# Loops, a row-wise fetch and half-height matmuls in the two attention cores of a five-part model

## The chip, the core and the metric

The kernel runs on one core of a Trainium2 chip. The core has five engines with instruction streams of their own: TensorE (PE in the profile, with its weight loads as PEld), VectorE (DVE), ScalarE (ACT), GpSimd (POOL) and SyncE (SP, which here only issues DMAs). Sixteen DMA engines move data between the core's on-chip memory (SBUF) and DRAM; TensorE writes to PSUM, from which the vector and scalar engines read. The metric is the time of one execution on the device in microseconds.

## The reference

An input of 8 sequences of 512 tokens with 128 features passes through: single-head attention with a post layer norm; a 16-head causal attention (head size 8) and an 8-expert top-2 feed-forward; a 16-head attention with relative positions; and a low-rank feed-forward with GELU. The change touches the two 16-head attentions:

```python
# causal: softmax over keys of masked q.k / sqrt(8), times v, 16 heads of 8 features
scores = einsum('bqhd,bkhd->bhqk', q, k);  scores = where(mask, -inf, scores)
ctx = einsum('bhqk,bkhd->bqhd', softmax(scores / sqrt(8)), v)
# relative: content term plus position term, the latter shifted by one column more in each row
AC = einsum('bihd,bjhd->bhij', q + u_bias, k)
BD = rel_shift(einsum('bihd,jhd->bhij', q + v_bias, r))
ctx = einsum('bhij,bjhd->bihd', softmax((AC + BD) * 8 ** -0.5), v)
```

## The kernel before

The program is a row of phases, each a block in which the five engines run their own streams and meet only through semaphores: `phase_attention`, `phase_project`, `phase_causal`, `phase_merge`, `phase_experts`, `phase_project`, `phase_relative`, `phase_merge`, `phase_last`. Tensors pass from one phase to the next through DRAM. The tiles of a phase carry its letter: a_, b_, c_ (causal), m_, e_, d_, r_ (relative), n_, f_.

**Causal and relative** work on 32 items, an item being one sequence and a group of four heads. A query or key vector of 8 float32 numbers is held as six bfloat16 pieces, so that one product contracts over 48 partitions. In `phase_causal` each engine runs `step` 32 times, written out by a Python loop in `steps` (L759): there is no branch in it.

**The relative phase** is the longest. For item n it has 16 tiles of 128 queries by 512 keys (four heads by four blocks of queries; u counts them):
- The *content* tile (L2013) is one matmul of `qu` and `k` into `ps_ac`, 128x512.
- The *wide* tiles (L2004) are the position term before the shift. Each is 32 queries against a window of positions, in two parts where the window crosses a border, packed side by side into the PSUM banks `ps_wide`; ScalarE copies each bank to `wide` (L2083) and, after half an item, sends `wide` to a DRAM tensor, `skew` (L2088). SyncE fetches it back with a row pitch one element shorter (`fetch`, L1917), which makes the shift; it lands in `shifted`.
- VectorE adds content and `shifted` and takes the row maximum (L2138), then subtracts it (L2146). TensorE turns the tile with four transposes (`turn_tile`, L2020), ScalarE takes exponentials (L2104), and TensorE multiplies them with the values and a column of ones (`value_head`, L2033, once per head). ScalarE copies the sums to `osb` (L2094) and SyncE stores them.

In TensorE's `step` the order for each u is: content tile of u+2, transposes of u, one bank (two at u = 7 and 15) of the wide tiles of item n+2, and at every fourth u a head's value matmuls. At u = 14 the content tile is the first of item n+1, and it first waits for that item's `qu` and `k` (`loaded`).

`qv` has one buffer for each of two items, and `r` stands on partitions 0 to 47 and on 64 to 111. An item uses one half, but the matmuls of before take all 128 partitions, the others holding zeros: VectorE clears `qv`, `r`, `qu` and `k` at the phase's start (L2151), and SyncE's first loads wait for that (`pad_set`).

SyncE's `step` for item n issues in order: values `v9` of n+1; the stores of n-1; the second half of `fetch` for n+1; the first half for n+2; `qu` and `k` of n+2, which wait until all content tiles of n are done (L1940); `qv` of n+4. ScalarE issues the sends.

`eng.Fori` (used by other phases) is a loop on the engine itself: a register counts, and a compare-and-branch goes back. Waits inside it that depend on the counter need register arithmetic first.

Of the kernel before, what the change touches and what calls it, by code (L numbers as in the profile page):

```python
# [6 lines left out]
BF16 = mybir.dt.bfloat16  # L7
# [6 lines left out]
P = 128  # L14
NB = 8
L = 512
# [3 lines left out]
G = 4  # L20
# [649 lines left out]
def phase_causal(nc, sems, qk_stacks, v9_in, mask_in, ident_in, ctx_out):  # L670
# [25 lines left out]
    with ExitStack() as ctx:  # L696
# [62 lines left out]
        def steps(step, eng):  # L759
            for n in range(NI):  # L760
                step(n // SLOTS, n % SLOTS, min(SLOTS, NI - 1 - n))
# [1062 lines left out]
def phase_relative(nc, sems, qu_stacks, qv_stacks, k_stacks, v9_in, r_stack, ident_in, skew_dram, ctx_out):  # L1824
# [5 lines left out]

# [8 lines left out]
    with ExitStack() as ctx:  # L1839
# [12 lines left out]
        qv = sb("qv", [P, 2, G, L + 2], BF16)  # L1852
# [4 lines left out]
        shifted = sb("shifted", [P, 2, TG * W])  # L1857
# [11 lines left out]
        v_loaded = [sem("v_loaded0"), sem("v_loaded1")]  # L1869
# [18 lines left out]
        def steps(step, eng):  # L1888

            for n in range(NI):  # L1890
                step(n // STEP, n % STEP, n == 0, min(4, NI - 1 - n))
# [6 lines left out]
        def _(sp):  # L1898
# [4 lines left out]

            def load_values(it, j):
                sp.dma_start(v9[:, j % 2, :, :], v9_in.rearrange("b p t (g v) -> b g p t v", g=NG)[it, j])\
                    .then_inc(v_loaded[j % 2], 16)

            def load_queries(it, j):
                at = ROWS * (j % 2)
                sp.dma_start(qv[at:at + SK, j % 2, :, 0:L], qv_stacks.rearrange("b r (g h) t -> b g r h t", h=G)[it, j])\  # L1910
                    .then_inc(qv_loaded[j % 2], 16)

            def fetch(it, j, c):
# [3 lines left out]
                sp.dma_start(shifted[:, j % 2, HT * W * c:HT * W * (c + 1) - Q],  # L1917
                             bass.AP(tensor=src.tensor, offset=src.offset + P - 1, ap=[[CW - 1, P], [1, HT * W - Q]]))\
# [5 lines left out]
            def step(it, j, first, left):  # L1924
                n = STEP * it + j
                if left >= 1:
                    sp.wait_ge(head_done, G * n + 2)
                    load_values(*after(it, j, 1))
# [9 lines left out]
                if left >= 2:  # L1938
                    sp.wait_ge(ac_ps, TG * (n + 1))
                    load(*after(it, j, 2))  # L1940
# [10 lines left out]
            sp.wait_ge(pad_set, 1)  # L1951
            load_queries(0, 0)
            load_queries(0, 1)
            sp.wait_ge(pad_set, 2)
# [4 lines left out]
            sp.wait_ge(pad_set, 4)  # L1959
            load(0, 0)  # L1960
            load_values(0, 0)
# [5 lines left out]
            load(0, 1)  # L1967
# [5 lines left out]
            for s in range(2):  # L1973
                sp.wait_ge(loaded[s], 32 * (NI // 2))
                sp.wait_ge(v_loaded[s], 16 * (NI // 2))
# [8 lines left out]
        def _(pe):  # L1984
            def wide_bank(n, g, s, c, bk):
# [30 lines left out]
            def turn_tile(n, s, u):  # L2016
                pe.wait_ge(s_ready, TG * n + u + 1)
                pe.wait_ge(exp_done, TG * n + u + 1)
                for j in range(NT):
                    last = pe.transpose(ps_keys[u % 2][:, j * P:(j + 1) * P],  # L2020
                                        shifted[:, s, W * u + j * P:W * u + (j + 1) * P], ident[:, :])
# [241 lines left out]
```

## Time and profile before

| | us |
|---|---|
| median of 3 runs | 2060.17 |
| lowest and highest | 2052.69, 2061.3 |
| the profiled execution | 2060.17 |
| its span, first to last instruction | 2058.6 |

The profiled execution is the median run; 1.6 us of its time lie outside the span. The page gives each engine's busy time, the span in 40 slices of 51.5 us, the DMA queues (q1 is SyncE's, q10 ScalarE's, q0 GpSimd's, q8 and q14 carry instructions), and groups of instructions by source line with what ended the idle time before them. Queries of the trace give the same for stretches of time. The causal phase lies at about 235 to 545 us, the relative phase at 1047 to 1940 us.

### The profile page before, as it was taken

To read this page: it belongs to the slowest core of one execution; us is meant where nothing else is said; L and a number is where in the kernel's file an instruction comes from. 1 tells how busy PE (TensorE), PEld (TensorE's weight loads), DVE (VectorE), ACT (ScalarE), POOL (GpSimd) and SP (SyncE) were. 2 spreads that over 40 slices of the span, in tenths; PEclk is the share of its full clock that TensorE was granted. 3 is DMA by queue.
4 is the path that set the end of the run, shared out by engine and by line. 5 is a ranking of instruction groups with operands and counts; after the bars stand their busy time and mean duration, and the time that the engine had idled before them with its cause. 6 is when DMAs were issued, how large, how long until landed. Compare 5 with 4: busy or idle time off the path is not lost. (4 is left out here: it accounts for less than half of the span.)

```text
span 2058.6 us, 49422 instructions
## 1 busy us (share of the span) xinstructions
PE 1542.1 (75%) x19079; PEld 972.4 (47%) x19079; DVE 1280.6 (62%) x3055; ACT 1040.3 (51%) x1996; POOL 345.7 (17%) x677
## 2 busy tenths in 40 slices
PE   6534277777539999995525888898899897888747
PEld 3212144444326666662213555555566555555423
DVE  6943677777156676663313677676777676777636
ACT  4433066667333322323424677676777675776333
POOL 4433145555240000002200000000000000000023
PEclk8867599999769999997767999999999999999869
DMA  2148222222352122114879999999999999999522
GB/s 72 42 136 269 57 54 67 67 66 48 97 173 85 57 83 87 57 62 136 266 182 361 351 381 375 383 377 378 392 379 380 370 337 371 366 378 373 153 63 62
DMA packets 132551, 431.76 MB, mean 210 GB/s; under 512 B 37296, under 2 KB 85328, under 8 KB 114736
## 3 DMA queue, kind: packets, MB, share of 16 engines
q1 hardware_dynamic: 108512, 248.86, 36.0%
q10 hardware_dynamic: 13104, 150.80, 18.4%
q0 software_dynamic: 10720, 29.11, 5.5%
q8 instruction: 150, 2.46, 0.5%
q14 instruction: 65, 0.53, 0.1%
HBM read 225.41 MB, written 203.03 MB: 208 GB/s over the span
## 5 line engine op out<-in xcount | busy, mean ns | idle before, releaser
L2138 DVE CUSTOM_DVE_ANT_0 r_shifted<-r_ps_ac,r_shifted 128x512 f32<-128x512 f32 x512 | 351.9, 687 | 270.3 <-PE r_ps_ac L2013 228.4
L2104 ACT ACTIVATE r_probs<-r_ps_keys 128x512 f32<-128x512 f32 x512 | 309.8, 605 | 218.8 <-PE r_ps_keys L2020 195.4
L2083 ACT ACTIVATE r_wide<-r_ps_wide 128x512 f32<-128x512 f32 (+1 forms) x576 | 329.9, 591 | 92.0 <-PE r_ps_wide L2004 91.6
L2020 PE MATMUL r_ps_keys<-r_ident,r_shifted 128*128 128x128 f32 x2048 | 323.6, 282 | 15.9 <-issue 9.3
L2020 PEld LDWEIGHTS r_ps_keys<-r_ident,r_shifted 128*128 128x128 f32 x2048 | 265.3, 146 | 63.4 <-issue 22.5
L2004 PE MATMUL r_ps_wide<-r_r,r_qv 128*32 128x96 bf16 (+12 forms) x6144 | 235.6, 254 | 66.1 <-issue 51.2
L2146 DVE TENSOR_SCALAR r_shifted<-r_shifted,r_mx 128x512 f32<-128x512 f32 x512 | 249.2, 487 | 18.3
L912 ACT ACTIVATE c_probs<-c_ps_keys 128x512 f32<-128x512 f32 (+1 forms) x384 | 174.2, 531 | 141.6 <-PE c_ps_keys L838 141.5
L2013 PE MATMUL r_ps_ac<-r_k,r_qu 128*128 128x512 bf16 x512 | 206.6, 404 | 27.2 <-DMA r_k<-stack 22.4
L2004 PEld LDWEIGHTS r_ps_wide<-r_r,r_qv 128*32 128x32 bf16 x6144 | 104.0, 97 | 166.3 <-issue 165.6
L1474 ACT ACTIVATE e_silu<-e_ps_a 128x1024 f32<-128x1024 f32 x64 | 65.7, 1027 | 216.1 <-PE e_ps_a L1407 216.0
L2033 PE MATMUL r_ps_out<-r_probs,r_v 128*9 128x128 f32 x4096 | 145.4, 276 | 23.5 <-issue 21.9
L975 DVE TENSOR_REDUCE c_mx_off<-c_ps_rows 128x2 f32<-128x768 f32 (+2 forms) x192 | 120.7, 685 | 53.3 <-PE c_ps_rows L809 53.3
L1121 POOL MEMSET n_zeros<- 128x4 f32 x1 | 0.1, 102 | 899.9 <-POOLq L1839 899.9
L1547 DVE TENSOR_TENSOR e_gu<-e_silu,e_ps_b 128x1024 f32<-128x1024 f32 x64 | 78.1, 1221 | 94.8 <-PE e_ps_b L1407 94.8
L1407 PE MATMUL e_ps_a<-e_hT_half,e_w_half 128*128 128x512 f32 x384 | 125.7, 463 | 4.3 <-DVE e_w_half L1602 4.3
L943 POOL TENSOR_SCALAR_AFFINE_SELECT c_probs<-c_probs 128x256 f32<-128x256 f32 x256 | 98.1, 407 | 151.4 <-ACT c_probs L912 151.2
L2033 PEld LDWEIGHTS r_ps_out<-r_probs,r_v 128*9 128x9 f32 x4096 | 105.9, 92 | 35.6 <-issue 29.3
L1422 PE MATMUL e_ps_o<-e_weighed,e_w 128*128 128x512 f32 x256 | 120.5, 594 | 0.0
L809 PE MATMUL c_ps_rows<-c_qk 48*128 48x128 bf16 (+2 forms) x896 | 75.1, 253 | 53.4 <-DVE c_mx_off L975 43.8
L2013 PEld LDWEIGHTS r_ps_ac<-r_k,r_qu 128*128 128x128 bf16 x512 | 49.2, 96 | 124.0 <-issue 72.9
L838 PE MATMUL c_ps_keys<-c_qk 50*128 50x512 bf16 (+3 forms) x512 | 91.6, 307 | 20.2 <-ACT c_probs L912 20.2
(216 smaller groups left out, 2104.1 us busy)
## 6 DMA issues: line engine op xcount, KB each, us to landing
skew<-r_wide ACTq DMA_DIRECT2D x64, 2224.0 KB, 13.8
r_shifted<-skew SPq DMA_DIRECT2D x64, 2160.0 KB, 14.9
e_weight_all<-weights SPq DMA_DIRECT2D x8, 2048.0 KB, 7.7
c_qk<-qk_stacks POOLq DMA_DIRECT2D x64, 192.0 KB, 3.8
stack<-d_part SPq DMA_DIRECT2D x96, 128.0 KB, 2.6
qk_stacks<-b_part SPq DMA_DIRECT2D x48, 128.0 KB, 3.5
qk_stacks<-b_part POOLq DMA_DIRECT2D x48, 128.0 KB, 3.7
stack<-d_part POOLq DMA_DIRECT2D x48, 128.0 KB, 3.6
```

The source lines that it names most:

```text
L912: act.activation(probs[:, p, e, at:at + width], ps_keys[f % BANKS][:, 0:width], ACT.Exp, scale=SCALE)\
L975: last = dve.tensor_reduce(off[:, :, NT * p + b], ps[:, :, at:at + width], AX_X, ALU.max)
L1407: last = pe.matmul(ps[:, k, :], w[a][:, e, k * P:(k + 1) * P], hT_halves[b][:, s, :], start=(i == 0), stop=(i == 2))
L1422: last = pe.matmul(ps_o[s][:, :], w3[:, e, k * P:(k + 1) * P], weighed[:, e % 4, k, :], start=(e == 0 and k == 0), stop=(e == NE - 1 and k ...
L2004: last = pe.matmul(ps[Q * a:Q * a + Q, frm - lo:to - lo], qv[:, s, h, q0 + one:q0 + one + Q], r[:, g // 2, h, at:at + to - frm], start=Tru ...
L2013: pe.matmul(ps_ac[u % 2][:, :], qu[:, s, h, b * P:(b + 1) * P], k[:, s, h, :], start=True, stop=True)\
L2020: last = pe.transpose(ps_keys[u % 2][:, j * P:(j + 1) * P], shifted[:, s, W * u + j * P:W * u + (j + 1) * P], ident[:, :])
L2033: last = pe.matmul(ps_out[Q * b:Q * b + VW, h * P:(h + 1) * P], v9[:, s, j, h * VW:(h + 1) * VW], probs[:, h % 2, j, b * P:(b + 1) * P], s ...
L2083: act.activation(wide[:, s, c, lo:hi], ps_wide[bk % BANKS][:, 0:hi - lo], ACT.Copy).then_inc(wide_sb, 1)
L2104: act.activation(probs[:, h % 2, :, b * P:(b + 1) * P], ps_keys[u % 2][:, :].rearrange("p (j i) -> p j i", j=NT), ACT.Exp, scale=SCALE).th ...
L2138: dve.tensor_tensor_reduce(out=shifted[:, s, W * u:W * u + L], in0=ps_ac[u % 2][:, :], in1=shifted[:, s, W * u:W * u + L], scale=1.0, scal ...
L2146: dve.tensor_scalar(shifted[:, s, W * u:W * u + L], shifted[:, s, W * u:W * u + L], mx[:, u:u + 1], None, ALU.subtract).then_inc(s_ready, 1)
```

## The change

Seven edits, in `phase_causal` (1) and `phase_relative` (1 to 7):

1. `steps` becomes a loop on the engine. In the causal phase its body has 8 items and it runs 3 times, with the last 8 items written out behind it; in the relative phase its body has 4 items and it runs 6 times, with 4 items written out ahead and 4 behind.
2. `qv` becomes one buffer of which each item uses its own 48 partitions, and the wide matmuls name just those (`rows`).
3. `shifted` loses the gaps between its tiles, and `fetch` reads 8 runs of 512 elements in each partition, with a step of 544, where it read one run of 4320.
4. `qu`, `k` and `v9` share one semaphore and one `load`.
5. That `load` fills item n+1's buffers at the place where the values alone were loaded; the earlier load of n+2's `qu` and `k` goes.
6. The content matmul of item n+1 thus waits for the values too, and the wait ahead of `value_head` goes.
7. Only the two last columns of `qv`, and `qu` and `k`, are cleared; `qv`, `ident` and `r` load without waiting for a clear.

```diff
@@ phase_causal
         def steps(step, eng):
-            for n in range(NI):
-                step(n // SLOTS, n % SLOTS, min(SLOTS, NI - 1 - n))
+            with eng.Fori(0, ROUNDS - 1) as it:
+                for s in range(SLOTS):
+                    step(it, s, SLOTS)
+            for s in range(SLOTS):
+                step(ROUNDS - 1, s, SLOTS - 1 - s)
@@ phase_relative
-        qv = sb("qv", [P, 2, G, L + 2], BF16)
+        qv = sb("qv", [P, G, L + 2], BF16)
-        shifted = sb("shifted", [P, 2, TG * W])
+        shifted = sb("shifted", [P, 2, TG, L])
...
-            for n in range(NI):
-                step(n // STEP, n % STEP, n == 0, min(4, NI - 1 - n))
+            for j in range(STEP):
+                step(0, j, j == 0, 4)
+            with eng.Fori(1, NB - 1) as it:
+                for j in range(STEP):
+                    step(it, j, False, 4)
+            for j in range(STEP):
+                step(NB - 1, j, False, STEP - 1 - j)
...
-
-            def load_values(it, j):
                 sp.dma_start(v9[:, j % 2, :, :], v9_in.rearrange("b p t (g v) -> b g p t v", g=NG)[it, j])\
-                    .then_inc(v_loaded[j % 2], 16)
+                    .then_inc(loaded[j % 2], 16)
...
-                sp.dma_start(shifted[:, j % 2, HT * W * c:HT * W * (c + 1) - Q],
-                             bass.AP(tensor=src.tensor, offset=src.offset + P - 1, ap=[[CW - 1, P], [1, HT * W - Q]]))\
+                sp.dma_start(shifted[:, j % 2, HT * c:HT * (c + 1), :],
+                             bass.AP(tensor=src.tensor, offset=src.offset + P - 1, ap=[[CW - 1, P], [W, HT], [1, L]]))\
...
                     sp.wait_ge(head_done, G * n + 2)
-                    load_values(*after(it, j, 1))
+                    load(*after(it, j, 1))
...
-                if left >= 2:
-                    sp.wait_ge(ac_ps, TG * (n + 1))
-                    load(*after(it, j, 2))
...
+                rows = slice(ROWS * s, ROWS * s + SK)
...
-                                                 qv[:, s, h, q0 + one:q0 + one + Q],
-                                                 r[:, g // 2, h, at:at + to - frm],
+                                                 qv[rows, h, q0 + one:q0 + one + Q],
+                                                 r[rows, g // 2, h, at:at + to - frm],
...
-                    pe.wait_ge(v_loaded[s], 16 * use)
-                    pe.sem_inc(bank_marks, 1)
...
-                            pe.wait_ge(loaded[1 - s], 32 * uses(it + (j + 1) // STEP, (j + 1) % STEP))
+                            pe.wait_ge(loaded[1 - s], 48 * uses(it + (j + 1) // STEP, (j + 1) % STEP))
...
-            for stack in (qv, r, qu, k):
+            dve.memset(qv[:, :, L:L + 2], 0.0).then_inc(pad_set, 1)
+            for stack in (qu, k):
```

SyncE's DMAs of one item in the middle of the relative phase, before (names are destination and source tiles, then the shape; `skew_0` and `skew_1` are the two halves, `stack` holds the projected queries and keys):

```order
L1905 DMA r_v<-v_1 128x4x36
L1948 DMA sums<-r_osb 9x4x128 x4
L1917 DMA r_shifted<-skew_1 128x4320
L1917 DMA r_shifted<-skew_0 128x4320
L1901 DMA r_qu<-stack 48x2048
L1901 DMA r_k<-stack 48x2048
L1910 DMA r_qv<-stack 48x4x512
```

and the same of the changed kernel, from the first items, which are written out:

```order
L1907 DMA r_qu<-stack 48x2048
L1907 DMA r_k<-stack 48x2048
L1909 DMA r_v<-v_1 128x4x36
L1949 DMA sums<-r_osb 9x4x128 x4
L1921 DMA r_shifted<-skew_1 128x8x512
L1921 DMA r_shifted<-skew_0 128x8x512
L1914 DMA r_qv<-stack 48x4x512
```

The loads of `qu` and `k` moved from behind an item's two fetches to the front of the next item's, joined to the values, and each fetch has 8 rows in a partition in place of one.

VectorE's clears at the start of the relative phase, before:

```order
L2151 MEMSET r_qv 128x2056
L2151 MEMSET r_r 128x4096
L2151 MEMSET r_qu 128x2048
L2151 MEMSET r_k 128x2048
```

and of the changed kernel:

```order
L2145 MEMSET r_qv 128x4
L2147 MEMSET r_qu 128x2048
L2147 MEMSET r_k 128x2048
```

The clear of `r` is gone and that of `qv` is four elements wide; no load but that of `qu`, `k` and `v9` stands behind one.

## Rows read from the trace of the kernel before

**Rows 1.** Page, part 2: busy tenths and DMA rate in 40 slices of the span.

```profile
PE   6534277777539999995525888898899897888747
DVE  6943677777156676663313677676777676777636
DMA  2148222222352122114879999999999999999522
GB/s 72 42 136 269 57 54 67 67 66 48 97 173 85 57 83 87 57 62 136 266 182 361 351 381 375 383 377 378 392 379 380 370 337 371 366 378 373 153 63 62
```

**Rows 2.** Stretches: from:to, length, busy us by engine (instructions), granted clock, DMA share, GB/s.

```profile
235.00:545.00 310.00, 234.06 (x4256) 143.06 (x4256) 213.79 (x352) 190.46 (x417) 152.98 (x345) 0.92 0.25 56
1095.00:1909.00 814.00, 702.29 (x12168) 460.43 (x12166) 563.29 (x1487) 556.79 (x1067) 0.00 (x0) 0.95 1.00 371
```

**Rows 3.** The copy of the sums, line 2094, once per item.

```profile
L2094 ACT ACTIVATE r_osb<-r_ps_out x32: 592/606/608, 1137.1 to 1930.4; 128x512 f32<-128x512 f32 x32
```

**Rows 4.** DMA, 1200 to 1800 us: packets, queues, issues with size and us to landing.

```profile
DMA packets 37240, 224.45 MB, mean 374 GB/s; under 512 B 15518, under 2 KB 23246, under 8 KB 25374
...
q1 hardware_dynamic: 30520, 118.28, 55.8%
q10 hardware_dynamic: 6624, 104.76, 43.3%
...
skew<-r_wide ACTq DMA_DIRECT2D x45, 2224.0 KB, 13.9
r_shifted<-skew SPq DMA_DIRECT2D x46, 2160.0 KB, 15.1
```

**Rows 5.** DMA, 560 to 594 us: stores in rows of 2 KB.

```profile
DMA packets 3186, 5.79 MB, mean 170 GB/s; under 512 B 368, under 2 KB 368, under 8 KB 3184
...
q1 hardware_dynamic: 2548, 4.63, 38.5%
```

**Rows 6.** DMA, 1935 to 1950 us: loads in rows of 2 KB on two queues.

```profile
q1 hardware_dynamic: 1229, 2.26, 54.4%
q10 hardware_dynamic: 1348, 2.07, 48.9%
```

**Rows 7.** Waits, 1150 to 1850 us: total us, times, longest us.

```profile
PEld r_ps_wide L2004 <- issue: 111.6, 449, 3.9
...
PE r_ps_ac L2013 <- DMA r_k<-stack: 20.8, 6, 5.9
```

**Rows 8.** Timeline, weight loads: start, us, engine, line, tiles, [idle before].

```profile
1524.44 0.10 PEld L2013 LDWEIGHTS r_ps_ac<-r_k,r_qu 128*128 128x128 bf16 x1 [0.22 <-issue]
...
1528.51 0.22 PEld L2004 LDWEIGHTS r_ps_wide<-r_r,r_qv 128*32 128x32 bf16 x12 [0.17 <-issue]
1528.70 0.80 PEld L2033 LDWEIGHTS r_ps_out<-r_probs,r_v 128*9 128x9 f32 x32
```

**Rows 9.** Timeline, one item: the values' issue, and the next item's first content tile.

```profile
1498.94 0.55 SPq L1905 DMA_DIRECT2D r_v<-v  x1
...
1514.76 0.10 PEld L2013 LDWEIGHTS r_ps_ac<-r_k,r_qu 128*128 128x128 bf16 x1 [0.22 <-issue]
```

**Rows 10.** Tile r_v: its loads from issue to landing.

```profile
DMA to landing us min/median/max: 10.5/14.4/21.6
```

**Rows 11.** Timeline, the start of the relative phase.

```profile
1049.24 0.84 SPq L1910 DMA_DIRECT2D r_qv<-stack  x2
1050.02 3.47 DVE L2151 MEMSET r_r<- 128x4096 f32 x1 [0.80 <-issue]
1053.91 1.61 SPq L1957 DMA_DIRECT2D r_r<-r_stack  x2
1068.56 1.73 PE L2004 MATMUL r_ps_wide<-r_r,r_qv 128*32 128x32 bf16 x36 [9.57 <-issue]
```

**Rows 12.** Waits, 1940 to 2058 us, where the last phase runs loops on the engines.

```profile
PEld f_ps_h L1738 <- issue: 14.5, 50, 0.8
```

More of the change, by code:

```diff
@@ L1868, in phase_relative @@
         loaded = [sem("loaded0"), sem("loaded1")]
-        v_loaded = [sem("v_loaded0"), sem("v_loaded1")]
         qv_loaded = [sem("qv_loaded0"), sem("qv_loaded1")]
@@ L1902, in load @@
                                  src.rearrange("b r (g h) t -> b g r h t", h=G)[it, j]).then_inc(loaded[j % 2], 16)
-            def load_values(it, j):
                 sp.dma_start(v9[:, j % 2, :, :], v9_in.rearrange("b p t (g v) -> b g p t v", g=NG)[it, j])\
-                    .then_inc(v_loaded[j % 2], 16)
+                    .then_inc(loaded[j % 2], 16)
             def load_queries(it, j):
                 at = ROWS * (j % 2)
-                sp.dma_start(qv[at:at + SK, j % 2, :, 0:L], qv_stacks.rearrange("b r (g h) t -> b g r h t", h=G)[it, j])\
+                sp.dma_start(qv[at:at + SK, :, 0:L], qv_stacks.rearrange("b r (g h) t -> b g r h t", h=G)[it, j])\
                     .then_inc(qv_loaded[j % 2], 16)
@@ L1949, in store @@
                                  osb[Q * b:Q * b + VW, :, :]).then_inc(stored, 16)
-            sp.wait_ge(pad_set, 1)
             load_queries(0, 0)
             load_queries(0, 1)
-            sp.wait_ge(pad_set, 2)
             sp.dma_start(ident[:, :], ident_in).then_inc(consts, 16)
@@ L1958, in _ @@
                              r_stack.rearrange("r (o g h) t -> g r o h t", g=2, h=G)[s]).then_inc(r_loaded, 16)
-            sp.wait_ge(pad_set, 4)
+            sp.wait_ge(pad_set, 3)
             load(0, 0)
-            load_values(0, 0)
             sp.sem_inc(stored, 64)
@@ L1966, in _ @@
             load_queries(0, 2)
-            load(0, 1)
             fetch(0, 1, 0)
@@ L1973, in _ @@
             for s in range(2):
-                sp.wait_ge(loaded[s], 32 * (NI // 2))
-                sp.wait_ge(v_loaded[s], 16 * (NI // 2))
+                sp.wait_ge(loaded[s], 48 * (NI // 2))
                 sp.wait_ge(qv_loaded[s], 16 * (NI // 2))
@@ L2020, in turn_tile, with value_head @@
                     last = pe.transpose(ps_keys[u % 2][:, j * P:(j + 1) * P],
-                                        shifted[:, s, W * u + j * P:W * u + (j + 1) * P], ident[:, :])
+                                        shifted[:, s, u, j * P:(j + 1) * P], ident[:, :])
                 last.then_inc(keys_ps, 1)
-            def value_head(n, s, h, use=None):
+            def value_head(n, s, h):
                 pe.wait_ge(exp_done, TG * n + NT * (h + 1) + 2)
                 if h == 0:
-                    pe.wait_ge(v_loaded[s], 16 * use)
-                    pe.sem_inc(bank_marks, 1)
                     pe.wait_ge(out_sb, n + 1)
@@ L2057, in step @@
                     if u % NT == 1 and u > NT:
-                        value_head(n, s, u // NT - 1, uses(it, j))
+                        value_head(n, s, u // NT - 1)
             pe.wait_ge(consts, 16)
@@ L2064, in _ @@
                     last = pe.transpose(ps[:, j * P:(j + 1) * P], ident[:, :], ident[:, :])
-            pe.wait_ge(pad_set, 4)
+            pe.wait_ge(pad_set, 3)
             pe.wait_ge(r_loaded, 32)
@@ L2071, in _ @@
                         wide_bank(n, n, n, c, bk)
-            pe.wait_ge(loaded[0], 32)
+            pe.wait_ge(loaded[0], 48)
             content_tile(0, 0, 0)
@@ L2137, in step @@
                     dve.sem_inc(marks, 1)
-                    dve.tensor_tensor_reduce(out=shifted[:, s, W * u:W * u + L], in0=ps_ac[u % 2][:, :],
-                                             in1=shifted[:, s, W * u:W * u + L], scale=1.0, scalar=LOWEST,
+                    dve.tensor_tensor_reduce(out=shifted[:, s, u, :], in0=ps_ac[u % 2][:, :],
+                                             in1=shifted[:, s, u, :], scale=1.0, scalar=LOWEST,
                                              op0=ALU.add, op1=ALU.max, accum_out=mx[:, u:u + 1])\
@@ L2145, in take_maximum @@
                 dve.wait_ge(ac_used, TG * n + u + 3)
-                dve.tensor_scalar(shifted[:, s, W * u:W * u + L], shifted[:, s, W * u:W * u + L], mx[:, u:u + 1], None,
+                dve.tensor_scalar(shifted[:, s, u, :], shifted[:, s, u, :], mx[:, u:u + 1], None,
                                   ALU.subtract).then_inc(s_ready, 1)
-            for stack in (qv, r, qu, k):
+            dve.memset(qv[:, :, L:L + 2], 0.0).then_inc(pad_set, 1)
+            for stack in (qu, k):
                 dve.memset(stack[:, :, :, :].rearrange("p s h t -> p (s h t)").bitcast(F32), 0.0)\
```

## The prediction

> **What bounds the kernel now.** I read the page's slices first [rows 1]. From slice 23 to slice 37 the DMA row stands at 9 and the rate at 337 to 392 GB/s, while VectorE is at 6 to 7 and TensorE at 7 to 9; nowhere else is DMA full for long. That is the relative phase. The stretches come next [rows 2]: from 1095 to 1909 us the DMA share is 1.00 at 371 GB/s, TensorE is busy 702 of 814 us, VectorE 563 and ScalarE 557. The sums are copied once per item, 31 intervals from 1137.1 to 1930.4 us [rows 3], so an item takes 25.6 us, of which TensorE has about 112 / 814 = 14% or 3.6 us idle. The DMA view says what fills the sixteen engines [rows 4]: in 600 us the two hardware queues take 55.8% and 43.3%, in all 99%, and nearly all bytes are the sends and fetches of the skewed scores, two of each per item.
>
> So the phase goes at the pace of the DMA engines, and TensorE's idle time is where that shows. The waits view spreads it [rows 7]: many short waits and some of up to 3.9 us for nothing but issue, and 20.8 us in 6 waits for `k`. TensorE alone, 86% busy, is close behind. The causal phase is different: DMA share 0.25, TensorE busy 234 of 310 us, VectorE 214 [rows 2], no engine full, a chain of short hand-overs.
>
> **The fetch (edit 3), the largest term.** Now a fetch is 128 runs of 4320 elements, 2160 KB = 2.21 MB; afterwards 1024 runs of 512, 2048 KB = 2.10 MB. Queue q10, nearly all sends in long runs, moves 104.76 MB in 43.3% of 600 us = 259.8 us, so 403 GB/s [rows 4]. At that rate a fetch occupies the engines for 5.5 us. For 2 KB runs I have two rows. Stores in such rows move 4.63 MB in 38.5% of 34 us = 13.1 us, 354 GB/s [rows 5], which makes 5.9 us of the new fetch. Loads on two queues at once move 4.33 MB in 103.3% of 15 us = 15.5 us, 279 GB/s [rows 6], which makes 7.5 us. If only the bytes counted it would be 5.2 us. So a fetch changes by -0.3 us (bytes alone), +0.4 or +2.0. I take +0.8, nearer to the single-queue row, because the other queue's packets in this stage are few and long (6624 packets against 30520 [rows 4]), so that most short ones have no neighbour. 62 of the 64 fetches lie in the full stretch: 62 x 0.8 = +50 us, with ends -19 and +124. Nothing hides it, since DMA is what is full.
>
> What the profile shows here is 354 GB/s for 2 KB rows against 403 for long ones [rows 4, 5]. The Trainium skill, DMA: Bandwidth & Descriptors, section Why small descriptors are slow (HBM only), puts a fixed 3 cycles or so on each packet beside one cycle per 32 bytes. By it a 2 KB run costs 67 cycles for 64, the new fetch would take an estimated 1% less than the old one with its 5% more bytes, and this term would be zero. The rows are against it, as they show 12% and not 5%; but the row is of stores, so it stays as the first rival.
>
> **The wide matmuls (edit 2).** The count stays at 192 per item and the columns too, so their own time should. What changes is the seam: a weight load of another shape of array use waits. From value matmuls (9 columns) to the content tile stand 0.22 us, from transposes to wide 0.17, but from wide to values nothing (1528.51 to 1528.70 without an idle mark) [rows 8]; both of these now use all rows and a narrow strip of columns. Afterwards one uses 48 rows and the other 128. I charge that seam 0.2 us, four times per item: 0.8 us of TensorE. Bounds 0 and 0.9.
>
> **Registers in the loops (edit 1).** Waits that depend on the counter need arithmetic. The loops of the last phase are the nearest row: 14.5 us of issue waits in 50 times before one group, 0.3 us each, at most 0.8 [rows 12]; 0.2 of it is the seam that straight code has as well [rows 8], which leaves 0.1 us. TensorE has one to three waits at each of the 16 u, some 30 in an item: 0 us if the arithmetic runs ahead of the queued matmuls, 3 us if it never does. I take 0.5. With the seam TensorE's work grows by 1.3 us per item (0 to 3.8), where it has 3.6 idle, and the item gets 1.6 us longer through the fetches: that DMA time hides it; uncovered, it would be 31 x 1.3 = 40 us. I charge +8. In the causal phase, where only the queues cover it, +3, bounds 0 and, at 0.3 us per item, 10.
>
> **The branches back (edit 1).** Five in the relative phase, two in the causal. A small loop costs below 0.8 us [rows 12]; but these bodies are long, and an instruction fetch in the full stretch has let TensorE stand for up to 3.9 us [rows 7]. At 3 us, half of it absorbed, 5 x 1.5 = +8; causal 2 x 1.5 = +3. Ends: 0 and 7 x 4 x 2 = 56, if two blocks come one after the other. The idle issue waits of several us are what the trace shows. The Trainium skill, Runtime: NRT & Kernel Launch, section Instruction fetch mechanics, says a taken branch to a page outside the window stalls for a DMA fetch of it and advises unrolling; by it each of the seven costs its fetch, which is the term charged.
>
> **The loads (edits 4 to 6).** `qu` and `k` were issued some 26 us ahead of their use and still cost 20.8 us of waiting in all [rows 7]. They now go out where the values do. In one item that is 1498.94 us, and the first content tile of the next item is at 1514.76 [rows 9]: 15.8 us, against 14.4 us to landing in the median and 21.6 at most [rows 10]. That is tight. But the new order puts them ahead of both fetches instead of behind, and takes the 384 KB of `qu` and `k` out from in front of the values. I charge 0 beyond the waits that are there; SyncE's queue holds nothing else that is needed sooner. It is the second rival.
>
> **The start (edit 7).** The loads of `r` were issued at 1053.91 behind the clear of 3.47 us and the one of `qv`; they can go right after those of `qv` and `ident`, at about 1048.6. The first wide matmul at 1068.56 waited for them [rows 11]. Saved: 5.3 us; I take -5, with 0 and -6 as ends.
>
> **Sum**, in the profiled execution: 2058.6 + 50 + 8 + 3 + 8 + 3 - 5 = 2125.6, and 1.6 outside the span: 2127 us. That execution is also the median, so nothing is to be moved.
>
> **Rivals.**
> 1. *Short runs are as cheap as long ones.* The DMA term is 0; then the rest decides: 2060 + 8 + 3 + 8 + 3 - 5 = 2077. For it: 2 KB stores are just 12% slower. Against: the two-queue row.
> 2. *The loads come late.* TensorE waits at u = 14 for `qu`, `k` and `v9` in every item. With 15.8 us of lead and, behind two more DMAs of 1 us of issue each, 16.4 us or more to landing, and up to 21.6, I put 3 us on an item; less the 21 us waited now, 31 x 3 - 21 = +72 on top of the forecast: 2199. Against: less stands in front of them.
> 3. *TensorE becomes the bound.* If the register arithmetic never runs ahead, TensorE has 3.8 us more; with a quarter of that absorbed by its idle time an item takes 25.6 + 2.8 = 28.4 us, where the fetches alone make it 27.2: 31 x 1.2 = +37 in place of the +8, and the branches in full (+11): 2167. For it: it is busy 86% now. Against: its idle time would have to be needed all the same.
> 4. *Faster.* If the DMA engines are paced by bytes, each fetch gives back 0.3 us: 62 x -0.3 = -19; loads ahead of the fetches end the waits for `k`, -21 at most, of which DMA lets perhaps a third through, -7; with the start -5 and loops hidden altogether the time is 2029 to 2040. It decides as soon as the rate with 2 KB runs stays above about 385 GB/s and the branches cost under 1 us. For it: 5% of the fetched bytes go, and DMA is at 1.00. Against: both rows of 2 KB runs are below that rate.
> 5. *The edit does nothing it says*: the relative phase keeps its 25.6 us per item because TensorE's idle absorbs all: 2060 within 8.
>
> **How the numbers follow.** Forecast 0.40, rival 1 0.17, rival 2 0.18, rival 3 0.12, rival 4 0.06, rival 5 0.07. A measurement of this kernel tells apart about 0.5%, that is 10 us. Slower takes the forecast and rivals 1 to 3 (0.87, of which 0.02 may fall short): 0.85. Same: 0.08. Faster: 0.07. The range leaves out rival 4, most of rival 5 and the upper part of rival 2: 2064 to 2200.
>
> **What would show it.** In the changed profile: the DMA share still 1.00 from about 1090 us on, but the rate nearer 350 than 371 GB/s; packets of the stretch up from some 60 to some 100 per us; an item at about 27.5 us between copies of the sums; a gap of 0.2 us ahead of the value weight loads; issue waits of some us on TensorE every fourth item; the first wide matmul some 5 us earlier in its phase; the causal phase within 6 us of its 310. The forecast is wrong if the DMA share falls below 0.95 (then waits decide, rivals 2 and 3), if waits for `k` or `v9` pass 60 us, or if the item stays at 25.6 us.

## Result and the profile of the changed kernel

The changed kernel takes 2130.25 us (median of 4 runs, 2122.72 to 2138.53), the kernel before 2060.74 us beside it (2052.69 to 2069.07): a ratio of 1.0319, 95% interval 1.0277 to 1.0361. (The ratio rests on 21 executions of the changed kernel, whose median is 2127.27 us: it makes the change 66 us, the medians of four make it 69.5.) The forecast was 2127 us. The total came out, several of its terms did not, and their errors cancelled; most of what follows is about that. Ratios are taken over fast executions alone, which leaves out one slow execution of e4 and one of e8 below; the medians include them. The profiled execution took 2133.48 us with a span of 2131.9 us, 73.3 us above the 2058.6 us of before.

First the page of the changed kernel, the slices of the span (compare [rows 1]) and the two queues.

```profile
PEclk8866599899659999987658999898989798889869
DMA  2157222222451211217898999898999899999521
GB/s 69 45 167 225 58 64 55 55 64 47 117 179 45 94 70 54 102 36 210 244 294 294 345 354 345 306 359 292 370 337 360 302 337 352 343 350 331 175 66 59
```

The stage where DMA stands at 8 and 9 is the same, but the rate falls to 292 to 370 GB/s, and the granted clock dips at 7 and 8 inside the stage. The stretches, laid as in [rows 2] (from:to, length, busy us by engine, granted clock, DMA share, GB/s), and the copies of the sums of the causal and the relative phase, for [rows 3]:

```profile
235.00:557.00 322.00, 240.70 (x4240) 144.62 (x4240) 213.45 (x352) 191.09 (x417) 152.06 (x341) 0.89 0.23 53
1102.00:1982.00 880.00, 748.51 (x12168) 474.06 (x12168) 563.86 (x1488) 559.29 (x1067) 0.00 (x0) 0.88 0.97 337
...
L922 ACT ACTIVATE c_osb<-c_ps_out x33: 597/597/606, 258.7 to 555.2; 128x512 f32<-128x512 f32 x33
L2089 ACT ACTIVATE r_osb<-r_ps_out x32: 592/602/606, 1155.0 to 2004.3; 128x512 f32<-128x512 f32 x32
```

The same row of the causal copies in the kernel before:

```profile
L919 ACT ACTIVATE c_osb<-c_ps_out x33: 597/597/605, 261.2 to 543.0; 128x512 f32<-128x512 f32 x33
```

So the 31 intervals of the relative phase grew from 793.3 to 849.3 us (27.4 us per item for 25.6), and the causal copies from 281.8 to 296.5 us. These two, 56.0 + 14.7 us, are nearly all of the 73.3. TensorE's busy time in the stretch grew by 46 us, from 702 to 749, with the same 12168 matmuls, while the granted clock went from 0.95 to 0.88. Most of that growth is not from the loops, as e3 shows below.

What TensorE waits for, 1170 to 1930 us (total us, times, longest), compare [rows 7], and the DMA view of 600 us, compare [rows 4]:

```profile
PEld r_ps_ac L2010 <- issue: 113.7, 312, 6.1
PEld r_ps_wide L2001 <- issue: 100.7, 449, 2.6
PEld r_ps_out L2028 <- issue: 38.5, 64, 2.7
PE r_ps_ac L2010 <- DMA r_v<-v: 28.8, 7, 5.8
PE r_ps_ac L2010 <- issue: 23.4, 6, 5.8
...
DMA packets 72633, 202.76 MB, mean 338 GB/s; under 512 B 14233, under 2 KB 21289, under 8 KB 67116
q1 hardware_dynamic: 66444, 105.22, 57.9%
q10 hardware_dynamic: 6055, 95.78, 38.2%
r_shifted<-skew SPq DMA_DIRECT2D x42, 2048.0 KB, 16.7
```

The fifth line has grown from one wait of 2.0 us to 6 of 3.9 us in the mean, for nothing but issue ahead of a content tile. A timeline shows two stops of TensorE about such a place (start, us, engine, line, tiles, and in brackets the idle time ahead of it); the last four lines are stretches about it, laid as in [rows 2]:

```profile
1335.72 0.60 PE L2010 MATMUL r_ps_ac<-r_k,r_qu 128*128 128x512 bf16 x1 [4.99 <-DMA r_v<-v]
1336.51 0.69 DVE L2133 CUSTOM_DVE_ANT_0 r_shifted<-r_ps_ac,r_shifted 128x512 f32<-128x512 f32 x1 [6.03 <-PE r_ps_ac L2010]
...
1345.71 0.60 PE L2010 MATMUL r_ps_ac<-r_k,r_qu 128*128 128x512 bf16 x1 [5.77 <-issue]
1346.50 0.69 DVE L2133 CUSTOM_DVE_ANT_0 r_shifted<-r_ps_ac,r_shifted 128x512 f32<-128x512 f32 x1 [6.83 <-PE r_ps_ac L2010]
1348.16 0.60 ACT L2099 ACTIVATE r_probs<-r_ps_keys 128x512 f32<-128x512 f32 x1 [7.50 <-PE r_ps_keys L2017]
...
1316.00:1330.00 14.00, 12.95 (x245) 8.35 (x237) 10.53 (x30) 10.78 (x22) 0.00 (x0) 1.00 1.05 341
1330.00:1336.00 6.00, 1.01 (x29) 0.73 (x19) 0.48 (x1) 0.53 (x2) 0.00 (x0) 0.86 0.98 391
1336.00:1355.00 19.00, 12.40 (x118) 6.89 (x117) 5.93 (x15) 5.51 (x11) 0.00 (x0) 0.51 0.87 315
1355.00:1369.00 14.00, 14.00 (x255) 9.14 (x257) 11.65 (x31) 12.06 (x24) 0.00 (x0) 1.00 0.88 293
```

The first stop is put down to the load of the values, issued at 1314.10 us (VectorE's own branch back, from 1330.1 us on, lies beside it); the second, marked issue, is the branch back of TensorE. The branch instructions are among the records of the trace, though no row of a view counts them: TensorE's five in this phase start at 1339.2, 1454.8, 1566.1, 1680.5 and 1793.1 us and last 6.36, 5.98, 4.17, 6.06 and 5.61 us. In the stretches the granted clock is 1.00, then, after TensorE has stood, 0.51 for 19 us (about 1.2 GHz, the lower of its two levels), then 1.00 again. The five intervals between the sums' copies that hold a branch back last 32.8 to 43.4 us, a mean of 38.2; the other 26 have a mean of 25.3. In the kernel before, the same places have 25.8 and 25.5. So the whole growth of the phase lies in the five, the load waits beside the branches included.

### The profile page after: what moved, and what is told of

Its sections match the earlier page's. It is cut to its first block and busy times, and to the rows that moved or that the text cites. A ratio compares the mean times of both kernels' runs of the same rounds, so it can differ in the third digit from the quotient of the medians.

```text
span 2131.9 us, 53638 instructions
## 1 busy us (share of the span) xinstructions
PE 1599.4 (75%) x19079; PEld 991.3 (46%) x19079; DVE 1275.6 (60%) x3054; ACT 1043.0 (49%) x1996; POOL 347.0 (16%) x677
## 5 line engine op out<-in xcount | busy, mean ns | idle before, releaser
L2017 PE MATMUL r_ps_keys<-r_ident,r_shifted 128*128 128x128 f32 x2048 | 337.2, 291 | 3.4 <-issue 1.4
L2017 PEld LDWEIGHTS r_ps_keys<-r_ident,r_shifted 128*128 128x128 f32 x2048 | 277.0, 151 | 62.9 <-issue 20.2
L2001 PE MATMUL r_ps_wide<-r_r,r_qv 48*32 48x64 bf16 (+12 forms) x6144 | 240.9, 259 | 50.8 <-issue 34.1
L2010 PE MATMUL r_ps_ac<-r_k,r_qu 128*128 128x512 bf16 x512 | 214.1, 419 | 68.6 <-DMA r_v<-v 31.7
L2141 DVE TENSOR_SCALAR r_shifted<-r_shifted,r_mx 128x512 f32<-128x512 f32 x512 | 249.2, 487 | 18.3
L2001 PEld LDWEIGHTS r_ps_wide<-r_r,r_qv 48*32 48x32 bf16 x6144 | 103.8, 96 | 151.4 <-issue 150.0
L2028 PE MATMUL r_ps_out<-r_probs,r_v 128*9 128x128 f32 x4096 | 155.7, 290 | 23.7 <-issue 23.0
L841 PE MATMUL c_ps_keys<-c_qk 50*128 50x512 bf16 (+3 forms) x512 | 95.5, 317 | 28.2 <-ACT c_probs L915 19.7
```

The lines of the kernel that those rows point to most:

```text
L2001: last = pe.matmul(ps[Q * a:Q * a + Q, frm - lo:to - lo], qv[rows, h, q0 + one:q0 + one + Q], r[rows, g // 2, h, at:at + to - frm], start= ...
L2010: pe.matmul(ps_ac[u % 2][:, :], qu[:, s, h, b * P:(b + 1) * P], k[:, s, h, :], start=True, stop=True)\
L2017: last = pe.transpose(ps_keys[u % 2][:, j * P:(j + 1) * P], shifted[:, s, u, j * P:(j + 1) * P], ident[:, :])
L2028: last = pe.matmul(ps_out[Q * b:Q * b + VW, h * P:(h + 1) * P], v9[:, s, j, h * VW:(h + 1) * VW], probs[:, h % 2, j, b * P:(b + 1) * P], s ...
L2141: dve.tensor_scalar(shifted[:, s, u, :], shifted[:, s, u, :], mx[:, u:u + 1], None, ALU.subtract).then_inc(s_ready, 1)
```

## Experiments

The 12 kernels are each the kernel before with one part of the change, unless said otherwise. Each was timed against it (medians of the kernel before 2061.00, 2060.59 and 2061.25 us in the three sets); microseconds of difference are by the medians. They are ordered by question.

### The loop of the relative phase

**e1_loop_rel**: edit 1 in `phase_relative` alone.

```diff
-            for n in range(NI):
-                step(n // STEP, n % STEP, n == 0, min(4, NI - 1 - n))
+            for j in range(STEP):
+                step(0, j, j == 0, 4)
+            with eng.Fori(1, NB - 1) as it:
+                for j in range(STEP):
+                    step(it, j, False, 4)
+            for j in range(STEP):
+                step(NB - 1, j, False, STEP - 1 - j)
```

> The kernel before with the relative phase's loop alone (edit 1 there). Theory A, from the changed kernel's trace (five items that hold a branch back last 33 to 35 us, the others near 26.5): five branches of about 6.5 us each, plus a lower clock behind them, +30 to +45 us, and the items without a branch unchanged at 25.6 us. Theory B, the prediction's: the register arithmetic and the branches together +16 us, spread over the items, and the fetch is what costs.

Measured: 2104.56 us, ratio 1.0203 (1.0167 to 1.024): +43.6 us, the largest effect of any part. Its five intervals with a branch back last 35.4 to 42.1 us (mean 40.0, for 25.8 before), the other 26 a mean of 24.8, which is 0.8 less than before: a part of each stop is won back behind it. The cost sits at the branches.

**e5_loop_rel8**: the same loop with a body of 8 items, so that 2 branches go back instead of 5; the arithmetic on the counter stays.

```diff
+            with eng.Fori(0, (NB - 2) // 2) as i2:
+                for half in range(2):
+                    for j in range(STEP):
+                        step(2 * i2 + 1 + half, j, False, 4)
```

> The kernel before with the relative phase looped as in the first run, but with 8 items in the body: 3 rounds, so two branches back in place of five; the register arithmetic is the same. If the branches cost (11 us for each item that holds one), the loss falls from +43.6 us to two fifths, +17 us (2078). If the arithmetic costs, or the longer time of every item, it stays at +44 us (2105).

Measured: 2076.31 us, ratio 1.0087 (1.0052 to 1.0121): +15.7 us, 36% of e1's cost where two of five branches make 40%. The cost goes with the number of branches, as far as intervals of 7 us tell; nothing is seen that would be left for the register arithmetic, and e1's other 26 intervals are no longer than before.

**e6_loop_pe_only** puts the loop on TensorE alone; **e7_loop_not_pe** puts it on SyncE, ScalarE and VectorE and leaves TensorE written out.

```diff
-            steps(step, pe)
+            looped(step, pe)
```

> The kernel before with the loop of the relative phase on TensorE alone; the other engines run straight code. Theory: TensorE alone stands 6 us at each of five branches, and it is the closest behind the DMA engines, so most of the loss remains, +25 to +35 us. Rival: the three engines' stalls add up one behind the other (11 us lost where each stands 6), then TensorE's share is about half, +15 to +22 us, and the other engines' run shows the other half.

> The kernel before with the loop of the relative phase on SyncE, ScalarE and VectorE, and straight code on TensorE. If TensorE's stall makes the loss: +5 to +15 us, since these engines have 30% idle time. If the stalls of the engines follow each other and add up: +20 to +30 us, and this run and the one with the loop on TensorE alone sum to +44 us.

Measured: 2099.45 us, ratio 1.0185 (1.0142 to 1.0228), +38.9 us, and 2078.11 us, ratio 1.0088 (1.0054 to 1.0123), +17.5 us. TensorE's branches carry most; the two sum to 56, so in e1 part of the stops lie beside each other. The timeline of e6 shows why a branch costs so much (two of its five places):

```profile
1321.67 0.60 PE L2023 MATMUL r_ps_ac<-r_k,r_qu 128*128 128x512 bf16 x1 [6.26 <-issue]
1327.25 1.12 PE L2030 MATMUL r_ps_keys<-r_ident,r_shifted 128*128 128x128 f32 x4 [4.97 <-issue]
1328.46 0.60 ACT L2114 ACTIVATE r_probs<-r_ps_keys 128x512 f32<-128x512 f32 x1 [12.33 <-PE r_ps_keys L2030]
...
1435.54 0.61 PE L2023 MATMUL r_ps_ac<-r_k,r_qu 128*128 128x512 bf16 x1 [6.04 <-issue]
1441.69 1.11 PE L2030 MATMUL r_ps_keys<-r_ident,r_shifted 128*128 128x128 f32 x4 [5.55 <-issue]
```

TensorE stands twice behind each branch: 5.3 to 6.3 us ahead of the first content tile, and after that one tile another 5.0 to 6.1 us ahead of the transposes. No engine but TensorE has a loop here, so no other engine's branch is behind the second stop. Over the five places the two make 56.6 us. The sums' copies of that execution (1134.1 to 1976.4 us) take 49 us more than before; by the medians the kernel takes 39 us more.

The packets of the instruction queue q8, 16 KB each, say what TensorE stood for. One of them ran inside e6's second stop at the first place (DMA view of 1321.9 to 1327.2 us: packets, MB, share):

```profile
q8 instruction: 1, 0.02, 1.1%
```

In the records it lands at 1325.73 us, 1.5 us ahead of the transposes at 1327.25; at the other four places the packet lands 1.4 to 1.5 us ahead of them. The branch itself ends 1.1 to 1.8 us after a packet of q8 has landed, at all 21 long branches of TensorE in the five kernels that loop it (e1, e5, e6, e8 and the changed kernel). So at both stops TensorE waits for code to arrive, 16 KB at a time. In e6 TensorE needs the second packet after one content tile; in the changed kernel it runs 4.2 us before it stands again, for 1.6 to 2.4 us (four of the five places), and goes on 1.3 to 1.5 us after that packet has landed. Where the loop's first instruction lies in its 16 KB may make this difference; no run varied it.

Straight code waits for its packets too, though more briefly. In the kernel before TensorE has 23 stops above 1.5 us between 1150 and 1850 us; 19 of them, 47 us together, end 1.2 to 1.7 us after a packet of q8 has landed, one of them at 1702.2 us after 3.8 us. They are about half of TensorE's 87 us of idle time there. The forecast took one stop of 3.9 us for such a fetch and read the idle time as a whole as the mark of full DMA engines.

### The loop of the causal phase

**e8_loop_causal**: edit 1 in `phase_causal` alone.

```diff
+            with eng.Fori(0, ROUNDS - 1) as it:
+                for s in range(SLOTS):
+                    step(it, s, SLOTS)
+            for s in range(SLOTS):
+                step(ROUNDS - 1, s, SLOTS - 1 - s)
```

> The kernel before with the causal phase looped alone (edit 1 there). Prediction: +6 us (+3 arithmetic, +3 branches). From the changed kernel's trace: TensorE stands 4.5 to 4.9 us at each of two branches, and the phase is 13 us longer, so +10 to +14 us.

Measured: 2084.34 us, ratio 1.01 (1.007 to 1.0131), +23.8 us (+20.6 by the ratio; the runs spread from 2069.76 to 2102.34). In its profile the causal copies run from 260.0 to 556.8 us, 15.0 us longer than before; all intervals are 8.7 us except one of 10.1 and two of 15.0 and 15.9 where the branches stand. The first of these, with a stretch around it:

```profile
336.22 0.13 PEld L841 LDWEIGHTS c_ps_keys<-c_qk 50*128 50x128 bf16 x2 [4.50 <-issue]
336.23 0.50 PE L841 MATMUL c_ps_keys<-c_qk 50*128 50x384 bf16 x1 [4.22 <-issue]
337.29 1.89 DVE L978 TENSOR_REDUCE c_mx_off<-c_ps_rows 128x2 f32<-128x768 f32 x3 [5.40 <-PE c_ps_rows L812]
...
331.00:337.00 6.00, 1.78 (x47) 1.40 (x37) 0.89 (x2) 1.92 (x5) 0.40 (x1) 0.88 0.08 16
```

The DMA share is 0.08 there, so the stop of 4.5 us needs no busy queues. The items away from the branches did not change by a tenth of a microsecond, so no cost of the arithmetic is seen here either. The phase accounts for 15 us; the other 9 of the medians are not placed.

### The fetch

**e2_fetch_rows**: edit 3 alone, 8 runs of 512 elements per partition.

```diff
-                sp.dma_start(shifted[:, j % 2, HT * W * c:HT * W * (c + 1) - Q],
-                             bass.AP(tensor=src.tensor, offset=src.offset + P - 1, ap=[[CW - 1, P], [1, HT * W - Q]]))\
+                sp.dma_start(shifted[:, j % 2, HT * c:HT * (c + 1), :],
+                             bass.AP(tensor=src.tensor, offset=src.offset + P - 1, ap=[[CW - 1, P], [W, HT], [1, L]]))\
```

> The kernel before with the fetch in 8 runs of 512 elements per partition alone (edit 3). Theory B, the prediction's: 0.8 us per fetch on full DMA engines, +50 us, an item at 27.2 us. Theory A: most of the change is in the branches, the fetch gives +10 to +25 us (0.2 to 0.4 us per fetch). If bytes alone counted: -19 us.

**e11_fetch_4** has 4 runs of 1056 elements in the old layout, **e10_fetch_16** two DMAs of 8 runs of 256 elements (16 runs of 1 KB) where the change has one:

```diff
+                for a in range(2):
+                    at = a * (L // 2)
+                    sp.dma_start(shifted[:, j % 2, HT * c:HT * (c + 1), at:at + L // 2],
+                                 bass.AP(tensor=src.tensor, offset=src.offset + P - 1 + at,
+                                         ap=[[CW - 1, P], [W, HT], [1, L // 2]]))\
+                        .then_inc(skewed[j % 2][c], 16)
```

> The kernel before with each fetch in 4 runs of 1056 elements per partition (two tiles and the gap between them, 2112 KB). By run count: 3 runs more at 4.7 us each, less half of the bytes' 19 us, so +5 us (2066). By bytes alone: -9 us (2051).

> The kernel before with each fetch as two DMAs of 8 runs of 256 elements per partition, so 16 runs of 1 KB in place of one of 17 KB (bytes as in the changed kernel). If the run count costs: 8 runs gave +13.7 us with 5% fewer bytes, so 7 runs more cost about 33 us, and 16 runs give another +38 us, 2110 to 2115 us. If the two 5% of bytes and the run count both matter little and the layout or the late landing does it, 2075 to 2085 us.

Measured: 4 runs 2064.72 us, ratio 1.0002 (0.9972 to 1.0032); 8 runs 2074.7 us, 1.0057 (1.0033 to 1.008); 16 runs 2106.08 us, 1.0221 (1.0176 to 1.0266), two more DMAs per item among it. So nothing, +13.7 (+11.7 by the ratio) and +45 us. The DMA view of e2, 1200 to 1800 us, and its waits from 1150 to 1850 us:

```profile
DMA packets 76821, 213.60 MB, mean 356 GB/s; under 512 B 15495, under 2 KB 23207, under 8 KB 70999
q1 hardware_dynamic: 70294, 110.32, 59.0%
q10 hardware_dynamic: 6433, 101.92, 41.2%
r_shifted<-skew SPq DMA_DIRECT2D x45, 2048.0 KB, 20.6
...
PE r_ps_ac L2013 <- DMA r_k<-stack: 39.5, 12, 6.8
DVE r_shifted L2138 <- DMA r_shifted<-skew: 33.4, 8, 6.0
```

Taken per item, q1 went from 55.8% of 25.6 = 14.3 us to 59.0% of 26.05 = 15.4, and q10 from 11.1 to 10.7: together +0.7 us, and the item (807.6 / 31 = 26.05 us) +0.45. The fetch lands 20.6 us after its issue for 15.1 [rows 4], and VectorE now waits for it 8 times, 33.4 us; TensorE's waits for `k` doubled as well, from 20.8 us. But with 4 runs it lands after 19.3 us and the kernel lost nothing that could be measured, so the later landing alone is not shown to be the cost. The direction was right, the size a quarter of what was forecast.

### The loads, the rows, the clears

**e4_loads_late**: edits 4 to 6.

```diff
-                    load_values(*after(it, j, 1))
+                    load(*after(it, j, 1))
-                if left >= 2:
-                    sp.wait_ge(ac_ps, TG * (n + 1))
-                    load(*after(it, j, 2))
```

> The kernel before with qu, k and v9 loaded together at the place of the values (edits 4 to 6). Prediction: 0 (the wait for k of about 21 us stays about what it is). Rival 2 of the prediction: 3 us of waiting in each item, +70 us. Between them, from the changed kernel's trace: 7 waits for v9 with 29 us in all, so +5 to +10 us.

Measured: 2080.71 us, ratio 1.0092 (1.0059 to 1.0126): +19.7 us by the medians. In its profile, an execution of 2076.79 us, the content tile waits for the values, 1150 to 1850 us:

```profile
PE r_ps_ac L2004 <- DMA r_v<-v: 31.8, 10, 6.7
```

Before it was 20.8 us in 6 for `k` [rows 7]. The 31 intervals between the sums' copies take 811.6 us, 18.3 more; 11 of them are seen as waiting for loads, the rest is not placed.

**e3_half_rows_clears**: edits 2 and 7 together.

```diff
-                                                 qv[:, s, h, q0 + one:q0 + one + Q],
-                                                 r[:, g // 2, h, at:at + to - frm],
+                                                 qv[rows, h, q0 + one:q0 + one + Q],
+                                                 r[rows, g // 2, h, at:at + to - frm],
```

> The kernel before with wide matmuls of 48 rows, one buffer of qv, and the short clears (edits 2 and 7). Prediction: 0.8 us more of TensorE per item, hidden, and 5 us saved at the start: -5 to 0 us. Rival: the seam between wide and value matmuls is not hidden, or the granted clock in the relative phase falls from 0.95 with the half-height matmuls: +10 to +25 us, and the share of the clock would be near the 0.88 of the changed kernel.

Measured: 2063.87 us, ratio 1.0014 (0.9989 to 1.004): no cost or gain above the spread, and at most 8 us. The seam that I charged is seen as waits: waits of the values' weight loads for issue rise from 19 to 35 between 1150 and 1850 us, and to 64 in the changed kernel, but their sum stays (25.8 us before, 23.4 here).

```profile
PEld r_ps_out L2032 <- issue: 23.4, 35, 2.7
...
1095.00:1909.00 814.00, 723.10 (x12029) 459.59 (x12033) 550.05 (x1455) 552.27 (x1056) 0.00 (x0) 0.91 0.99 364
```

The last line, against the same stretch of before [rows 2], shows more. Without any loop the granted clock is 0.91 for 0.95, and over the whole kernel all 12 executions have 0.867 to 0.876, those of before 0.876 to 0.890. TensorE is busy 60.1 ns per matmul (723.10 / 12029) for 57.7 (702.29 / 12168), which over the 12168 matmuls of that stretch makes 29 us; e9 has 60.1 as well; e1, at the same clock of 0.91 for its loop, has 58.2. Hence the half-height matmuls, and not the loops, bring most of the 46 us by which TensorE's busy time grew, and the clock is not all of it. The kernel's time hardly followed: the lower clock of the rival came, its 10 to 25 us did not. That edit 2 does this and not edit 7, whose clears end before the stretch, is argued, as no run has it alone.

### All but the loops, and less DMA

**e9_after_straight**: the changed kernel with both loops written out again, so edits 2 to 7 of the change.

```diff
-            with eng.Fori(1, NB - 1) as it:
-                for j in range(STEP):
-                    step(it, j, False, 4)
...
+            for n in range(NI):
+                step(n // STEP, n % STEP, n == 0, min(4, NI - 1 - n))
```

> The changed kernel with both loops written out again (edits 2 to 7 alone). If the parts add, before + 13.7 (fetch) + 2.9 (half rows, clears) + 19.7 (loads) = 2097 us. If they overlap because a full DMA queue makes both waits, less: the changed kernel is only 69 us slower than before though the parts measured alone sum to 100 us, so about 2075 to 2085 us.

Measured: 2080.64 us, ratio 1.0096 (1.0068 to 1.0123), +19.4 us. The parts alone (13.7 + 2.9 + 19.7) sum to 36.3, so they partly cover each other; that it is the late fetch and the late loads that do is not shown. The granted clock of the stretch is 0.92 here, near e3's. The changed kernel is 49.6 us above it, where its two loops alone cost 43.6 + 23.8 = 67.4, so loops and the rest cover each other too.

**e12_values_grouped** looks from the other side: it takes packets away from DMA, though not bytes. The values of a sequence are loaded once for its four items, in rows of 2304 B, where each item loaded 512 pieces of 144 B.

```diff
-            def load_values(it, j):
-                sp.dma_start(v9[:, j % 2, :, :], v9_in.rearrange("b p t (g v) -> b g p t v", g=NG)[it, j])\
-                    .then_inc(v_loaded[j % 2], 16)
+            def load_values(it):
+                sp.dma_start(v9[:, it % 2, :, :], v9_in[it]).then_inc(v_loaded[it % 2], 16)
```

> The kernel before with the values of the relative phase loaded once per sequence for all four head groups (128 rows of 2304 bytes) in place of once per item (512 runs of 144 bytes). If DMA time sets the pace, the 512 small runs per item matter though they are 74 KB: 32 per engine at about 20 ns, 0.65 us, of which 0.45 us per item goes: -14 us (2047). If bytes decide: 0.

Measured: 2062.53 us, ratio 1.0001 (0.9975 to 1.0027): nothing, where 14 us less was expected if packets cost time. Its DMA view, 1200 to 1800 us:

```profile
DMA packets 25404, 221.87 MB, mean 370 GB/s; under 512 B 3391, under 2 KB 10787, under 8 KB 13668
q1 hardware_dynamic: 18834, 118.09, 56.0%
q10 hardware_dynamic: 6475, 102.40, 42.0%
```

A third of the packets is gone (25404 for 37240, [rows 4]) and the queues' shares still sum to 98%. By the records the 144 B pieces had taken 20 ns each, 2.5% of the engines' time between 1200 and 1800 us, and their 2304 B rows take 1.2%; but the fetch's packets of 17 KB now take 703 ns for 689. So the share is time in which packets were under way, and part of what was freed was filled again. If that time set the pace, 1.3% of the stage would be some 10 us (an estimate from these), and the interval excludes a gain above 5. The bytes are the same, so a pace set by bytes is not excluded; the run's own expectation had that as 0. e11, which moves 2% fewer bytes in each fetch, was no faster either, where bytes alone would have given 9 us; but it has four runs for one, which may cost what the bytes gave. No experiment was faster than the kernel before, so there was none to combine further.

## Why the prediction was right in its total and wrong in its terms

- **What bounds the kernel: not confirmed.** The prediction had the relative phase going at the pace of the DMA engines and TensorE close behind. Of DMA it is shown that a third of the packets can go without a gain (e12) and that shorter runs cost (e2, e10); of TensorE, that 29 us more of its busy time cost at most 8 us, or 11 with the 3 saved at the start (e3), and that 6 us in which it stands cost most of themselves (e6). About half of TensorE's idle time in the kernel before is the wait for its own code (47 of 87 us), and whether full DMA engines lengthen that wait was not tried. No run took a clear amount of bytes away, so what bounds the phase stays open.
- **The fetch, +50: oversized; +13.7 alone.** The failed step was the factor, 0.8 us for each of 62 fetches, and that nothing would hide it. Per fetch the queues grew by (15.4 + 10.7 - 14.3 - 11.1) / 2 = 0.35 us, which is near what the row of stores gave (+0.4) and not the +0.8 taken from between that and the two-queue row; and the item took 0.45 of the 0.7. The Trainium skill, DMA: Bandwidth & Descriptors, section Why small descriptors are slow (HBM only), made this term an estimated zero; e2's lower bound of +0.3% is against it, small as it is; e11, with runs of 4 KB, shows no cost.
- **The branches back, +8 and +3 in their two phases: undersized by far.** The loops alone, arithmetic included, give +43.6 and +23.8. The step that failed took one stop of 3 us, half of it absorbed. The records have 4.2 to 6.4 us in the changed kernel, and e6 has two stops in a row, 11.3 us per branch, with about a third absorbed. The far end had named the two blocks; the sum had not taken them. Even the far end of this term, 56 us for seven branches of two blocks each, lies under what e1 and e8 sum to (67). The Trainium skill, Runtime: NRT & Kernel Launch, section Instruction fetch mechanics, names this stall, a fetch by DMA of the page that the branch goes to, as one reason to unroll; the packets of q8 behind each branch and e1's 43.6 us agree.
- **Register arithmetic, part of the +8 and the +3: none seen.** So say e5 and the unchanged 8.7 us of the causal items. The wide matmuls' 0.8 us of TensorE per item is about right in size (29 us over the stretch) and was hidden as forecast, but it came with a lower clock that the prediction did not have, and not by the seam alone.
- **The causal phase within 6 us of 310: wrong.** It grew by 14.7 us, through two stops of TensorE.
- **The loads, 0: wrong; +19.7 alone.** Rival 2 named the mechanism, which I then priced at nothing in the sum. The 15.8 us of lead were as tight as the rows said; in e4's trace 10 of the loads were late, by 3 us each, not all of them. The step that failed is that less in front of them would make up for the shorter lead.
- **The start, -5: about -3, in the traces.** In the changed kernel the first wide matmul starts 16.0 us after the load of `qv` was issued (1077.37 from 1061.33), before 19.3 (1068.56 from 1049.24, [rows 11]). In e3 the first copy of the sums comes 3.0 us earlier than before (1134.1 for 1137.1 us).
- **The signs foretold.** An item of 27.5 us (27.4), a rate nearer 350 than 371 (337), issue waits every fourth item: seen. DMA share 1.00: 0.97. Packets some 100 per us: 72633 / 600 = 121; the forecast's own counts, 896 more for each fetch, would have given about that. None of the three signs that were to show the forecast wrong came (the share stayed above 0.95, the waits for the values, 28.8 us, below 60, and the item grew), although most of its terms were off: they tested the total, not the terms.

The parts alone measure 43.6 + 23.8 + 13.7 + 19.7 + 2.9 = 103.7 us, the change 69.5, the sum was 67. Against the parts it had 36 us too much on the fetch, and 74 too little on the rest: the relative loop (28, with the 8 for TensorE's work counted to it), the causal loop (18), the loads (20) and the start with the rows (8). That leaves 37 too little. The 34 us by which the parts cover each other (30 by the ratios), which the sum had left out, made up for that. That the forecast lies within 3 us of the result is luck: of its four large terms (fetch, relative loop, causal loop, loads) none came within a factor of two of what the runs measured.

What stays open: what bounds the relative phase, where shorter code for TensorE, with fewer packets on q8, is the untried experiment; why the half-height matmuls lower the granted clock and lengthen TensorE's busy time; which of the parts cover each other; and 9 us of e8 and 9 of e4 that no row places.

## What to carry to other kernels

A branch back over a long body, such as TensorE's here, is priced as a stop of about 5 to 6 us, perhaps two, times the branches, also where DMA is nearly idle; a body twice as long, with two branches for five, left 36% of the cost, and the counters' arithmetic cost nothing that was seen. Before an engine's share near 1.00 is taken for the bound, ask what would change if its work shrank: an experiment that takes work away tells more than a share, if it takes away the kind of work that costs, bytes or packets. Keep the ends of each term and add those too, since a total that fits can hold two errors that cancel.

## What was not expected of the hardware

- TensorE goes on 1.1 to 1.8 us after a 16 KB packet of the instruction queue has landed, at all 21 long branches that were traced, and 1.2 to 1.7 us after one at 19 of the 23 longer stops of straight code before.
- A taken branch back on TensorE took 4.2 to 6.4 us at all seven places of the changed kernel, in the causal phase as well (4.87 and 4.55 us), where the DMA share of the phase is 0.23. Straight code stood for at most 3.9 us for issue on TensorE in the kernel before [rows 7].
- VectorE and ScalarE start their next instruction 5.1 to 7.1 us after their branches in the relative phase of the changed kernel; SyncE, whose body is short, after 0.3 us.
- About these stops the granted clock is at 0.51 for 14 to 20 us each, five times in the relative phase. By an estimate from these, 5 x 17 x 0.5 / 880 = 0.05, they account for most of the fall from 0.95 to 0.88 in the stretch; e1 has 0.91 with the loop alone. But e3 has 0.91 and e9 0.92 without a loop, so a part of the fall comes with the half-height matmuls.
- Matmuls of 48 rows in place of 128 gave TensorE no time back: in e3 its busy time rose by 4% per matmul.
- Loading the values in 2304 B rows instead of 144 B pieces, a third fewer packets, changed nothing that could be measured.
